# A graph network in two layers: the 196-step pass of the first layer written out in full, with its offsets loaded for seven steps at a time

## The chip, the cores and the metric

The kernel runs on one core of one Trainium2 chip. The metric is the device time of one execution in microseconds (us); less is better. A core has five engines that work on their own instruction streams and meet through semaphores: PE (TensorE, matrix products; its weight loads are shown apart as PEld), DVE (VectorE), ACT (ScalarE), POOL (GpSimd) and SP (SyncE, which here only issues transfers). A letter q behind an engine's name (DVEq) marks work of its sequencer: waits, register arithmetic, and loads of registers from memory.

## The reference

6250 nodes with 64 features, 200000 edges sorted by their target node, two layers and a layer norm after each. Cut to what matters:

```python
def _L0_gnn_ref(z, e, src, dst):              # first layer
    zmax = jnp.max(z, axis=-1, keepdims=True)
    e0, e1 = e[:, 0, :], e[:, 1, :]
    q = GAMMA * zmax[src] * e1 + e0
    sum_q = segment_sum(q, dst, num_segments=n)
    sum_ac = segment_sum(e1, dst, num_segments=n)
    z_new = BETA * z + (1.0 - BETA) * sum_q / (sum_ac + 1e-06)
    deg = segment_sum(ones, dst, num_segments=n)
    return jnp.where(deg[:, None] > 0, z_new, z)

def _L1_gnn_ref(x, Wq, Wk, Wv, Wout, edge_index):   # second layer: attention
    s = einsum('hef,hef->eh', Q[:, receiver], K[:, sender]) * scale
    alpha = softmax of s over the edges of each receiver
    out = mean over heads of segment_sum(alpha * V[:, sender], receiver)
    return x + out @ Wout

x = layernorm(x + _L0_gnn_ref(x, edge_attr, src, dst))
x = layernorm(x + _L1_gnn_ref(x, Wq, Wk, Wv, Wout, stack([src, dst])))
```

## The kernel before, in words

The first layer reads all edge data once (102 MB) and goes through the edges in NS = 196 steps of 1024 edges. Since the edges are sorted by target, the targets of 512 edges lie close together, in a window of W = 24 nodes that begins at an offset known only at run time. The offsets (two for each step) stand in the first words of the on-chip table `visits`, of which partition 0 holds them one after another, so those of step t are the 32-bit words 2t and 2t + 1. In a step the engines do this:

- ACT (L1023) and PE (L1228, L1234) find the table value of each edge's source node: PE makes distances and, with a table, the lanes; DVE multiplies them with a one-hot mask (L688).
- DVE builds the one-hot of the targets inside the window (L664), sums the products (L694) and makes the mask for the next step (L668).
- POOL weighs the one-hot (L450), adds up the degrees (L464, L467) and adds them to `present` at the two offsets (L469, L471).
- PE multiplies the edge data with the weighed one-hots (L1243); these are the sums of the step. Two steps later DVE adds them to the accumulator `acc` at the two offsets (L673, two calls a step). After the last step `last_sums` does so for the last two.
- SP loads the edge data seven steps ahead (L335), and the source codes for PE (L328).

PE takes its work in order: lanes of a step, then the sums of the step before (these wait for POOL), then distances for a later one. DVE and POOL must know the offsets as register values. Both load them with a register load on their own sequencer, four words for two steps, in every even step: DVE at L683, for the steps t - 2 and t - 1, and POOL at L459, for t and t + 1. The loads are instructions of the engine's own stream, so nothing behind them starts before they are done.

The pass stands in an outer loop over passes, whose count is known only at run time; in these runs it is one. Inside it each engine has first HEAD = UN = 28 steps written out, and then a loop of 28 written-out steps (UN) that runs six times. So each engine goes back to the head of its loop five times in a pass, at the beginning of steps 56, 84, 112, 140 and 168. In the head the step's number is known when the program is built, in the loop it is computed from the loop's register. SP has the last 28 steps written out as well.

The second layer follows (L1346 to L1416 on PE): POOL gathers rows of the first layer's result, and the other engines make the attention of 391 chunks of 512 edges.

Of the kernel before, what the change touches and what calls it, by code (L numbers as in the profile page):

```python
# [22 lines left out]
def gnn_resnorm_kernel(nc, x, src, dst, edge, Wq, Wk, Wv, Wout, out):  # L23
# [17 lines left out]
    NS = -(-E // SC)  # L41
    TAIL = (E - (NS - 1) * SC) // CPP
    S1 = 7
    UN = 28
    HEAD = UN
    RQ = 7
    W = 24
# [7 lines left out]
    NC = -(-NCH // S2) * S2  # L55
    NBL = NC // S2
    EPAD = NC * CH
    TP_ = NC // CPP
    assert NS % UN == 0 and UN % S1 == 0 and UN % (4 * RQ) == 0 and 0 < TAIL <= P and (E - (NS - 1) * SC) % CPP == 0 and NC % CPP == 0
    assert NS * SC == EPAD and 2 * TP_ == NS and (NCH - H2) % U2 == 0 and NBL > SB and E - FULL * CH > 0 and (E - FULL * CH) % CPP == 0 and 2 * W <= D and TP_ % 16 == 2 and NS % 4 == 0  # L60
# [5 lines left out]
    with ctx:  # L66
        def sb(name, shape, dt=F32):
            return ctx.enter_context(nc.sbuf_tensor(name, shape, dt))
# [15 lines left out]
        AN = NPAD + 2 * W  # L84
# [26 lines left out]
        visits = sb("visits", [1, 7 * NC + 4], I32)  # L111
# [9 lines left out]
        present = O[:, 0:AN]  # L121
# [161 lines left out]
        def _(sp):  # L283
# [42 lines left out]
            def load_rows(g, slot):  # L326
                for q in range(4):
                    sp.dma_start(rows[slot][q * QT:q * QT + 3, :].rearrange("r (u e) -> r u e", u=2),  # L328
                                 codes_dram[:, bass.ds(g * 4 * SC, 4 * SC)].rearrange("r (u q e) -> r u q e", u=2, q=4)[:, :, q, :]).then_inc(lr1[slot], 16)
# [12 lines left out]
            def load_step(t, k, i):  # L342
                seg0, pair0 = sp.snap(segs, min_val=0), sp.snap(pairs, min_val=0)
                if not (isinstance(t, int) and t < S1):
                    sp.wait_ge(seg_done, seg0 + (t - S1 + 3))
                load_edges(t, k % S1)
                g = (k + 11) // 4
                if k % 4 == 1 and not (isinstance(t, int) and t + 11 > NS + 3):
                    if g >= RQ:
                        sp.wait_ge(b_done, pair0 + (2 * (g - RQ) + 2 + (0 if i is None else i * (UN // 2))))  # L350
                    load_rows(g + (0 if i is None else i * (UN // 4)), g % RQ)

# [3 lines left out]
            with sp.Fori(0, sp.value_load(visits[0:1, 7 * NC:7 * NC + 1], min_val=1, max_val=300)):  # L356
# [5 lines left out]
                for t in range(HEAD):  # L362
                    load_step(t, t, None)
                if NS > 2 * UN:
                    with sp.Fori(0, (NS - 2 * UN) // UN) as i:
                        for k in range(UN):
# [41 lines left out]
        def _(pool):  # L408
# [31 lines left out]
            pool.wait_ge(s_rel, 1)  # L440
            pool.memset(present, 0.0).then_inc(s_pres0, 1)

            lo_p = [pool.alloc_register(f"low{q}") for q in range(4)]
            pcc = pool.alloc_register("superchunk")
            over = pool.alloc_register("pass_over")
            pool.reg_mov(pcc, 1)
# [2 lines left out]
            def weighed(buf, z):  # L449
                return pool.tensor_tensor(buf[:, :, W:2 * W], buf[:, :, 0:W], z[:, :].unsqueeze(2).broadcast_to([P, SJ, W]), ALU.mult)  # L450

            def present_step(t, k):

                h2 = part[:, 0:4 * W].rearrange("p (h j w) -> p h j w", h=2, j=2)
                h1 = part[:, 4 * W:6 * W].rearrange("p (h w) -> p h w", h=2)
                hot4 = hz[k % 2].rearrange("p (h j) w -> p h j w", h=2)
                vv = pool.snap(pcc, min_val=1)
                if k % 2 == 0:
                    pool.load(lo_p, visits[0:1, bass.ds(t * 2, 4)])  # L459
                oa, ob = (present[:, bass.ds(pool.snap(r, min_val=0, max_val=AN - W), W)] for r in lo_p[k % 2 * 2:k % 2 * 2 + 2])  # L460
                pool.wait_ge(hot_done, vv)
                pool.wait_ge(zm_done, vv)
                weighed(hz[k % 2], zm[k % 4]).then_inc(hz_done, 1)
                pool.tensor_tensor(h2, hot4[:, :, 0:2, 0:W], hot4[:, :, 2:4, 0:W], ALU.add).then_inc(deg_read, 1)  # L464
                pool.wait_ge(deg_read, vv + 2)
                pool.wait_ge(deg_done, vv)
                pool.tensor_tensor(h1, h2[:, :, 0, :], h2[:, :, 1, :], ALU.add).then_inc(summed, 1)  # L467
                pool.wait_ge(summed, vv)
                pool.tensor_tensor(oa, oa, h1[:, 0, :], ALU.add).then_inc(deg_t, 1)  # L469
                pool.wait_ge(deg_t, vv)  # L470
                pool.tensor_tensor(ob, ob, h1[:, 1, :], ALU.add).then_inc(deg_done, 1)  # L471
                pool.reg_add(pcc, pcc, 1)
# [47 lines left out]
            for c in range(NCH):  # L520
                b, k = c // S2, c % S2
# [16 lines left out]
        def _(dve):  # L538
# [49 lines left out]
            low = wide[:, c4:2 * c4]  # L588
# [62 lines left out]
            link(dve.tensor_scalar(odd, odd, row_j[D:96, 1:2], None, ALU.add))  # L651


            lo_d = [dve.alloc_register(f"low{q}") for q in range(4)]
            tc = dve.alloc_register("superchunk")
            over = dve.alloc_register("pass_over")
            dve.reg_mov(tc, 1)
# [2 lines left out]
            def rel_of(t):  # L660
                return rel[:, bass.ds(t, 1), :].rearrange("p s j -> p (s j)")

            def hots(out, r):
                return dve.tensor_tensor(out, win_rel[:, :].unsqueeze(1).broadcast_to([P, SJ, W]),  # L664
                                         r.unsqueeze(2).broadcast_to([P, SJ, W]), ALU.is_equal)
# [7 lines left out]
                return dve.tensor_tensor(o, o, ps[:, h * 2 * W:(h + 1) * 2 * W].rearrange("p (q w) -> p q w", q=2), ALU.add)  # L673

            def lows(k):
                return [dve.snap(r, min_val=0, max_val=AN - W) for r in lo_d[k % 2 * 2:k % 2 * 2 + 2]]

            def sums_step(t, k):

                sums_of = not (isinstance(t, int) and t < 2)  # L680
                vv = dve.snap(tc, min_val=1)
                if sums_of and k % 2 == 0:
                    dve.load(lo_d, visits[0:1, bass.ds(t * 2 - 4, 4)])  # L683
                if sums_of:
                    la, lb = lows(k)
                dve.wait_ge(z_done, vv)
                dve.wait_ge(hi_done, vv)
                dve.tensor_tensor(picked[k % 2].rearrange("p (j w) -> p j w", j=SJ), psZ[k % 2][:, 0:SJ * LANES].rearrange("p (j w) -> p j w", j=SJ),  # L688
                                  hi_hot[k % 2].rearrange("p (w j) -> p j w", j=SJ), ALU.mult).then_inc(sel_done, 1)
                dve.wait_ge(seg_done, vv)  # L690
                dve.wait_ge(deg_read, vv)
                hots(hz[k % 2][:, :, 0:W], rel_of(t)).then_inc(hot_done, 1)
                dve.wait_ge(hot_done, vv)
                dve.tensor_reduce(zm[k % 4][:, :], picked[k % 2].rearrange("p (j w) -> p j w", j=SJ), AX_X, ALU.add).then_inc(zm_done, 1)  # L694
                if sums_of:
                    add_sums(la, psG[k % 2], 0).then_inc(half_added, 1)
                hi_hots(t + 1, (k + 1) % 2)
                if sums_of:
                    dve.wait_ge(half_added, vv)
                    add_sums(lb, psG[k % 2], 1).then_inc(add_done, 1)  # L700
                dve.reg_add(tc, tc, 1)  # L701

            def last_sums(k, vv):
                la, lb = lows(k)
                dve.wait_ge(seg_done, vv)
                dve.wait_ge(add_done, vv)
                add_sums(la, psG[k % 2], 0).then_inc(half_added, 1)
                dve.wait_ge(half_added, vv)
                add_sums(lb, psG[k % 2], 1).then_inc(add_done, 1)
# [11 lines left out]
            with dve.Fori(0, dve.value_load(fewest, min_val=1, max_val=300)):  # L721
                for t in range(HEAD):
                    sums_step(t, t)
                if NS > HEAD:
                    with dve.Fori(0, (NS - HEAD) // UN) as i:
                        for k in range(UN):
                            sums_step(i * UN + (HEAD + k), HEAD + k)
                dve.load(lo_d, visits[0:1, NC - 4:NC])
                v0 = dve.snap(tc, min_val=1)
                v1, v2 = dve.snap(v0 + 1, min_val=1), dve.snap(v0 + 2, min_val=1)  # L730
                now = dve.snap(over, min_val=1)
                last_sums(0, v0)
                last_sums(1, v1)
                dve.wait_ge(add_done, v2)
                dve.sem_inc(s_passd, 1)
                dve.wait_ge(s_passp, now)
                dve.tensor_scalar(visits[0:1, 0:NC], visits[0:1, 0:NC], float(W), float(AN - W), ALU.add, ALU.min)
                dve.tensor_scalar(rel[:, :, :].rearrange("p s j -> p (s j)"), rel[:, :, :].rearrange("p s j -> p (s j)"), -float(W), None, ALU.add).then_inc(s_moved, 1)
                dve.wait_ge(s_moved, now)
                dve.sem_inc(s_pass, 1)  # L740
                dve.reg_add(over, over, 1)
# [737 lines left out]
```

## Time and profile before

| | us |
|---|---|
| median of three runs | 3317.71 |
| lowest, highest of the runs | 3314.49, 3319.2 |
| the profiled execution | 3310.69 |
| its span, first to last instruction | 3308.5 |

The rows come from the profiled execution. Its times in the rows are us from the beginning of its span. The runs were timed apart from it.

### The profile page before, as it was taken

The numbers are of one execution on the slowest core, as the hardware profiler recorded it, in microseconds if no ns is written. First come the engines' busy times: TensorE is split into PE (matmuls) and PEld (weight loads), VectorE is DVE, ScalarE is ACT, GpSimd is POOL, SyncE is SP. The second block draws the span as 40 slices with busy tenths as digits, with TensorE's granted clock in tenths as the row PEclk, the third lists the DMA queues.
The fourth block names the chain that finished last, engine by engine and source line by source line (L and its number), as shares of the span: only waits on it lengthen the run. The fifth ranks groups of instructions, "written<-read, shape, count | busy, mean of one in ns | idle before, by whom it ended". The sixth has DMA issues, their size and how long they took to land.

```text
span 3308.5 us, 65825 instructions
## 1 busy us (share of the span) xinstructions
PE 2355.4 (71%) x18911; PEld 1731.2 (52%) x18912; DVE 1775.6 (54%) x6022; ACT 1311.4 (40%) x3789; POOL 1882.1 (57%) x2644
## 2 busy tenths in 40 slices
PE   3777777747676766766777777787777677777765
PEld 2666666725454544544545555554545455455444
DVE  7887777844444444444444444444444444444448
ACT  2544444343343433433434333333434333333433
POOL 3666666745556565665555656566665565556540
PEclk9999888665656566565655555655555555555668
DMA  4666666211111111111111111111111111111100
GB/s 136 211 199 198 193 196 195 53 21 29 34 29 36 35 29 36 36 29 35 35 28 35 29 34 29 35 36 30 35 36 28 34 36 27 33 28 36 28 16 21
DMA packets 175708, 196.91 MB, mean 60 GB/s; under 512 B 95203, under 2 KB 97939, under 8 KB 173265
## 3 DMA queue, kind: packets, MB, share of 16 engines
q1 hardware_dynamic: 125078, 138.90, 15.2%
q0 software_dynamic: 50048, 51.35, 8.3%
q8 instruction: 231, 3.78, 0.5%
q14 instruction: 351, 2.88, 0.3%
HBM read 184.87 MB, written 5.25 MB: 57 GB/s over the span
## 4 chain that ended last, share of the span: by engine, by line
PE 28%; another core or an unknown queue 22%; issue 22%; DVE 17%; ACT 6%; DVEq 4%; ACTq 1%; DMA 0%; POOL 0%; SPq 0%; POOLq 0%
PE psS L1406 8%; PE psV L1365 6%; PE psM L1365 5%; PE psT L1360 4%; DVE O L815 2%; DVE XS L664 2%; DVE big L673 1%; DVE nm_old L897 1%; ACT XT L1098 1%; DVE l_st L812 1%; PE psN L1355 1%; DVEq L683 1%; PE psX L1355 1%; DVEq L701 1%
## 5 line engine op out<-in xcount | busy, mean ns | idle before, releaser
L527 POOL DMA_INDIRECT XS<-x_dram,dst_bs x1564 | 1479.8, 946 | 1060.5 <-DVE O L815 578.5
L1365 PE MATMUL psV<-XS,PT 128*128 128x64 f32 x1568 | 334.1, 386 | 321.5 <-issue 213.6
L884 DVE TENSOR_REDUCE rmax<-psS 128x1 f32<-128x512 f32 x391 | 270.5, 692 | 544.3 <-remote 478.9
L1365 PE MATMUL psM<-XS,dst_bs 128*128 128x64 f32 x1560 | 334.4, 389 | 251.3 <-issue 149.8
L1365 PEld LDWEIGHTS psV<-XS,PT 128*128 128x128 f32 x1568 | 318.8, 301 | 357.1 <-issue 229.7
L1406 PE MATMUL psS<-XT,Ubuf 96*128 96x512 f32 x522 | 472.5, 1005 | 21.1 <-issue 9.4
L812 DVE SCALAR_TENSOR_TENSOR l_st<-l_st,alpha,rsum 64x1 f32 x782 | 169.8, 217 | 580.0 <-remote 443.6
L1365 PEld LDWEIGHTS psM<-XS,dst_bs 128*128 128x128 f32 x1560 | 322.7, 305 | 279.2 <-issue 163.8
L1142 ACT COPY PT<-psT 128x512 f32<-128x512 f32 x196 | 114.7, 585 | 643.7 <-remote 548.5
L1142 ACT COPY dst_bs<-psT 128x512 f32<-128x512 f32 x195 | 114.1, 585 | 517.3 <-remote 418.1
L1406 PE MATMUL psS<-dst_bs,Ubuf 96*128 96x512 f32 x260 | 236.3, 1009 | 9.4 <-issue 6.2
L1360 PE MATMUL psT<-ident,dst_bs 128*128 128x128 f32 x780 | 189.9, 391 | 17.8 <-ACT dst_bs L1132 15.7
L1360 PE MATMUL psT<-ident,Pm 128*128 128x128 f32 x784 | 194.3, 398 | 8.3 <-ACT Pm L1132 7.8
L1132 ACT ACTIVATE dst_bs<-psS,cur 128x512 f32<-128x512 f32 x195 | 134.0, 687 | 166.3 <-DVE cur L900 109.5
L1132 ACT ACTIVATE Pm<-psS,cur 128x512 f32<-128x512 f32 x196 | 134.7, 687 | 154.8 <-DVE cur L900 112.6
L1355 PEld LDWEIGHTS psN<-ident,XS 128*128 128x128 f32 x390 | 82.5, 214 | 213.6 <-issue 213.6
L1355 PEld LDWEIGHTS psX<-ident,XS 128*128 128x128 f32 x392 | 84.8, 217 | 208.5 <-issue 208.2
L450 POOL TENSOR_TENSOR XS<-XS,zm 128x192 f32<-128x192 f32 x196 | 115.5, 589 | 135.2 <-DVE zm L694 123.2
L806 DVE TENSOR_SCALAR XT<-big,win_ids 32x512 f32<-32x512 f32 x269 | 133.3, 496 | 72.5 <-issue 71.4
L1023 ACT ACTIVATE dst_bs<-psA,code_c 128x512 bf16<-128x512 f32 x98 | 67.3, 687 | 240.8 <-PE psT L1228 239.8
L1360 PEld LDWEIGHTS psT<-ident,Pm 128*128 128x128 f32 x784 | 150.4, 229 | 13.2 <-ACT Pm L1132 11.5
L1360 PEld LDWEIGHTS psT<-ident,dst_bs 128*128 128x128 f32 x780 | 144.5, 223 | 24.6 <-ACT dst_bs L1132 19.8
(276 smaller groups left out, 4347.6 us busy)
## 6 DMA issues: line engine op xcount, KB each, us to landing
big<-in_edge_attr_2x SPq DMA_DIRECT2D x195, 512.0 KB, 4.1
big<-dst_turned SPq DMA_DIRECT2D x49, 512.0 KB
XS<-x_dram,dst_bs POOLq DMA_INDIRECT x1564
O<-codes_dram SPq DMA_DIRECT2D x200, 6.0 KB
x_dram<-x SPq DMA_DIRECT2D x12, 128.0 KB, 2.0
out<-big SPq DMA_DIRECT2D x12, 128.0 KB
codes_dram<-O SPq DMA_DIRECT2D x3, 384.0 KB
big<-in_src SPq DMA_DIRECT2D x1, 768.0 KB
```

The costliest lines, as they stand in the source:

```text
L450: return pool.tensor_tensor(buf[:, :, W:2 * W], buf[:, :, 0:W], z[:, :].unsqueeze(2).broadcast_to([P, SJ, W]), ALU.mult)
L527: pool.indirect_dma_start(xs(k, j), None, x1_dram, bass.IndirectOffsetOnAxis(ap=idx2[b % SB][:, k * CPP + j:k * CPP + j + 1], axis=0)).the ...
L806: dve.tensor_scalar(t[D:96, :], dst_b[J // S2 % SB][:, J % S2 * CH:(J % S2 + 1) * CH], ids, None, ALU.not_equal).then_inc(s, 1)
L812: dve.scalar_tensor_tensor(out=ls, in0=ls, scalar=al[half], in1=rs[half], op0=ALU.mult, op1=ALU.add)
L884: dve.tensor_reduce(rmax[:, q:q + 1], psSc[q][:, :], AX_X, ALU.max)
L1023: last = act.activation(near[k % 2][:, h * CH:(h + 1) * CH], psD[k % 2][h][:, :], ACT.Relu, bias=code_c[:, 3:4], scale=-1.0)
L1132: act.activation(Pms[a][:, :], psSc[a][:, :], ACT.Exp, bias=cur[:, a:a + 1], accum_out=rsum[:, a:a + 1]).then_inc(exp_done, 1)
L1142: act.copy(PTs[a][:, :], psT[:, :]).then_inc(pt_done, 1)
L1355: last = pe.transpose(psXc[b][:, j * P:(j + 1) * P], two, ident[:, :])
L1360: last = pe.transpose(ps[:, j * P:(j + 1) * P], probs[:, j * P:(j + 1) * P], ident[:, :])
L1365: last = pe.matmul(ps, pt[:, j * P:(j + 1) * P], xs(k, j), start=(j == 0), stop=(j == CPP - 1))
L1406: pe.matmul(psSc[1 - a][:, :], Ubuf[1 - a][:, :], XT[(J - 1) % 3][:, :], start=True, stop=True).then_inc(s_done, 1)
```

## The change

UN becomes NS, so that HEAD is 196: on each engine all 196 steps of the pass are written out, the inner loop is gone (the conditions `NS > HEAD` and `NS > 2 * UN` are false), and every address that came from the loop's register becomes a constant. The outer loop over passes stays. With LG = 7, DVE and POOL have 14 registers for offsets in place of 4 and load 14 words in every seventh step: POOL in the steps 0, 7, 14, ..., 189, DVE in the steps 2, 9, 16, ..., 191, each 28 times a pass. The load that DVE did for the last two sums, after the last step, is gone, since their offsets came with the load of step 191.

```diff
-    UN = 28
+    UN = NS
+    LG = 7
     HEAD = UN
...
-            lo_p = [pool.alloc_register(f"low{q}") for q in range(4)]
+            lo_p = [pool.alloc_register(f"low{q}") for q in range(2 * LG)]
...
-                if k % 2 == 0:
-                    pool.load(lo_p, visits[0:1, bass.ds(t * 2, 4)])
-                oa, ob = (present[:, bass.ds(pool.snap(r, min_val=0, max_val=AN - W), W)] for r in lo_p[k % 2 * 2:k % 2 * 2 + 2])
+                if t % LG == 0:
+                    pool.load(lo_p, visits[0:1, t * 2:t * 2 + 2 * LG])
+                oa, ob = (present[:, bass.ds(pool.snap(r, min_val=0, max_val=AN - W), W)] for r in lo_p[t % LG * 2:t % LG * 2 + 2])
...
-            lo_d = [dve.alloc_register(f"low{q}") for q in range(4)]
+            lo_d = [dve.alloc_register(f"low{q}") for q in range(2 * LG)]
...
             def lows(k):
-                return [dve.snap(r, min_val=0, max_val=AN - W) for r in lo_d[k % 2 * 2:k % 2 * 2 + 2]]
+                return [dve.snap(r, min_val=0, max_val=AN - W) for r in lo_d[k % LG * 2:k % LG * 2 + 2]]
...
-                if sums_of and k % 2 == 0:
-                    dve.load(lo_d, visits[0:1, bass.ds(t * 2 - 4, 4)])
+                if sums_of and (t - 2) % LG == 0:
+                    dve.load(lo_d, visits[0:1, t * 2 - 4:t * 2 - 4 + 2 * LG])
                 if sums_of:
-                    la, lb = lows(k)
+                    la, lb = lows(t - 2)
...
-                dve.load(lo_d, visits[0:1, NC - 4:NC])
...
-                last_sums(0, v0)
-                last_sums(1, v1)
+                last_sums(NS - 2, v0)
+                last_sums(NS - 1, v1)
```

## Rows read from the trace of the kernel before

**Rows 1.** Busy time by stretch: head, loop, return to the loop's head, second layer.
```profile
core 0: us, PE busy (x) PEld busy (x) DVE busy (x) ACT busy (x) POOL busy (x), PEclk, DMA share, GB/s
92.00:136.00 44.00, 35.53 (x1024) 30.55 (x1020) 39.31 (x108) 22.75 (x36) 29.28 (x88) 1.00 0.71 218
140.00:205.00 65.00, 51.96 (x1493) 44.69 (x1490) 56.59 (x155) 32.24 (x52) 42.70 (x129) 1.00 0.69 214
205.00:219.00 14.00, 9.13 (x174) 8.11 (x176) 6.84 (x20) 4.42 (x8) 5.85 (x18) 0.64 0.42 125
730.00:3230.00 2500.00, 1802.96 (x6382) 1256.12 (x6381) 1154.13 (x4415) 972.96 (x3171) 1449.37 (x1532) 0.59 0.16 32
```

**Rows 2.** DVE in order of time: the beginning of the pass, steps 0, 2 and 3.
```profile
64.84 0.86 DVE L688 TENSOR_TENSOR Pm<-psV,PmX 128x392 f32<-128x392 f32 x1 [6.24 <-PE psV L1234]
...
70.38 0.86 DVE L688 TENSOR_TENSOR Pm<-psV,PmX 128x392 f32<-128x392 f32 x1 [1.36 <-PE psV L1234]
...
73.36 0.88 DVE L688 TENSOR_TENSOR PT<-psX,PmX 128x392 f32<-128x392 f32 x1 [0.75 <-PE psX L1234]
```

**Rows 3.** DVE in the head: three successive steps, 10 to 12.
```profile
91.33 0.89 DVE L688 TENSOR_TENSOR Pm<-psV,PmX 128x392 f32<-128x392 f32 x1 [0.44 <-issue]
...
93.61 0.87 DVE L688 TENSOR_TENSOR PT<-psX,PmX 128x392 f32<-128x392 f32 x1
...
96.31 0.88 DVE L688 TENSOR_TENSOR Pm<-psV,PmX 128x392 f32<-128x392 f32 x1 [0.45 <-issue]
```

**Rows 4.** DVE at the end of the loop: steps 193 to 195 and the last sums.
```profile
590.04 0.87 DVE L688 TENSOR_TENSOR PT<-psX,PmX 128x392 f32<-128x392 f32 x1
...
592.84 0.88 DVE L688 TENSOR_TENSOR Pm<-psV,PmX 128x392 f32<-128x392 f32 x1 [0.55 <-issue]
...
595.11 0.87 DVE L688 TENSOR_TENSOR PT<-psX,PmX 128x392 f32<-128x392 f32 x1
...
599.14 0.55 DVE L673 TENSOR_TENSOR big<-big,psM 128x48 f32 x2 [1.79 <-issue]
600.19 0.55 DVE L673 TENSOR_TENSOR big<-big,psN 128x48 f32 x2 [0.49 <-DVE big L673]
```

**Rows 5.** DVE at the first return to the loop's head, steps 55 to 58.
```profile
205.28 0.87 DVE L688 TENSOR_TENSOR PT<-psX,PmX 128x392 f32<-128x392 f32 x1
...
211.71 0.86 DVE L688 TENSOR_TENSOR Pm<-psV,PmX 128x392 f32<-128x392 f32 x1 [4.18 <-PE psV L1234]
...
216.04 0.86 DVE L688 TENSOR_TENSOR PT<-psX,PmX 128x392 f32<-128x392 f32 x1 [2.11 <-PE psX L1234]
...
219.04 0.88 DVE L688 TENSOR_TENSOR Pm<-psV,PmX 128x392 f32<-128x392 f32 x1 [0.76 <-PE psV L1234]
```

**Rows 6.** PE at the second return to the loop's head.
```profile
287.32 1.16 PE L1234 MATMUL psV<-table,dst_bs 128*128 128x49 bf16 x24 [3.90 <-issue]
288.41 0.94 PE L1243 MATMUL psN<-XS,big 128*64 128x24 f32 x13
```

**Rows 7.** DVE in the head: step 18 and the beginning of 19.
```profile
111.25 0.89 DVE L688 TENSOR_TENSOR Pm<-psV,PmX 128x392 f32<-128x392 f32 x1 [0.44 <-issue]
...
113.61 0.20 DVE L673 TENSOR_TENSOR big<-big,psM 128x48 f32 x1 [0.22 <-issue]
113.87 0.89 DVE L688 TENSOR_TENSOR PT<-psX,PmX 128x392 f32<-128x392 f32 x1
```

**Rows 8.** Register loads and register arithmetic, by line: ns min/median/max, first and last start.
```profile
L683 DVEq TENSOR_LOAD <-visits x97: 339/344/371, 68.3 to 592.3; - x97
L683 DVEq ALU_OP  x6: 40/40/40, 136.2 to 522.9; - x6
L673 DVEq FUSED_REGOPS  x392: 57/57/77, 71.6 to 600.4; - x196
L459 POOLq TENSOR_LOAD <-visits x98: 314/320/344, 59.0 to 594.0; - x98
L728 DVEq TENSOR_LOAD <-visits x1: 1453/1453/1453, 597.3 to 597.3; - x1
```

**Rows 9.** PE's last sums of the pass.
```profile
597.66 1.73 PE L1243 MATMUL psN<-XS,big 128*64 128x24 f32 x32 [1.13 <-POOL XS L450]
```

**Rows 10.** Waits in the loop between two returns, 145 to 200: total, times, longest.
```profile
POOL XS L450 <- DVE zm L694: 8.0, 15, 0.7
DVE Pm L688 <- issue: 5.5, 10, 0.5
```

## Prediction

> **What bounds the kernel now.** I read the busy time by stretch first [rows 1]. In the pass of the first layer DVE is busy 56.59 of 65.00 us (87%), PE 51.96, POOL 42.70, and PE has its high clock level (1.00 of 2.4 GHz) except around a return to the loop's head, where the mean is 0.64. The second layer, 2500 of 3308.5 us, is untouched by the change; POOL's gathers and the chain behind them set its pace. So only the 530 us of the pass can move.
>
> Next I read DVE in order of time, since it is the fullest, by the starts of L688, the first instruction of a step. A step without a register load ends 2.27 to 2.28 us after it began, in the head and in the loop alike, and leaves no wait of note in front of the next L688 [rows 3, 4]. A step that begins with a load comes 2.70 us after the one before in the head and 2.80 in the loop, with 0.44 or 0.55 us of idle time marked "issue": DVE waits for nothing but its own sequencer, which is in the load [rows 3, 4]. The reader is to see that the load stands openly on the path, while PE and POOL have room: POOL's first instruction of a step still waits for DVE in 15 of some 22 steps (55 us) of the stretch, 8.0 us in all [rows 10].
>
> Third, the returns to the loop's head [rows 5, 6]. At the first one the steps are 6.43, 4.33 and 3.00 us apart, where 2.79, 2.27 and 2.79 would be regular. PE stood for 3.90 us at the second one with nothing to wait for but its instructions, and then ran at its lower clock level for some steps (24 lane products in 1.16 us). The first steps of the head, which PE runs through without a jump, show no such stop.
>
> **Balance of the pass now.** From L688 of step 0 (64.84) to that of step 195 (595.11) are 530.3 us [rows 2, 4]. 195 steps of 2.27 are 442.7. The start takes 1.7 more than that: 73.36 - 64.84 - 3 x 2.27, in waits for PE [rows 2]. There are 97 loads [rows 8]; the first is hidden in the start, 12 in the head cost 2.70 less 2.28 = 0.42 each, 84 in the loop 2.79 less 2.27 = 0.52 each: 5.0 + 43.7 = 48.7. Two small stops in the head cost 0.35 each (one is step 18, 2.62 us long with a wait of 0.22 "issue" before its last addition [rows 7]): 0.7. What is left, 530.3 - 442.7 - 1.7 - 48.7 - 0.7 = 36.5, belongs to the five returns and the entry, 7.3 for each return. The first alone is 5.9 by its rows, so that is the right size.
>
> **The change part by part.** *The returns go:* -36.5. They are on the path, since DVE itself waits in them. What they give back is bounded below by the fetching of straight code: the small stops of the head, two in 28 steps, would be 14 in 196, 4.9 us in place of 0.7, so +4.2 (bounds 0 and 4.2; inside the loop I see none).
>
> *Addresses that become constants:* the register arithmetic goes, which shows only as 0.52 against 0.42 at a load; it is in the 48.7. Elsewhere it costs nothing now: DVE's 2.27 us of work covers it, the step being equally long in the head.
>
> *The 97 small loads go:* -48.7. POOL's 98 go too, at 0.32 each [rows 8]; they lie in POOL's waits for DVE, so I count nothing.
>
> *28 loads of 14 words come, on DVE:* 28 x P. P is the unknown that decides. The trace has only loads of four words, each at a multiple of four words: 0.344 us [rows 8], of which 0.42 less 0.344 = 0.08 more shows on the path. Lower bound: 14 words cost what four do, P = 0.42. Nearest rows above: one load of four words after the last step took 1.453 us [rows 8], so P = 1.53 if something like it happens regularly. Upper bound: 14 single transfers, each at the full 0.344: P = 4.9. In between: a load has its handling and its trips to memory. For the handling I take one register instruction of each kind on DVE, 0.040 + 0.057 [rows 8], and one trip for four words: 0.344 - 0.097 = 0.25 (an estimate). Then 14 words in fours are four trips, 1.10, P = 1.18; 14 words one by one are 0.097 + 14 x 0.25 = 3.60, P = 3.68. Which of the two? The words of the new loads begin at 14m: for every even m that is a multiple of four words as now, for every odd m it lies two words beside one, which no load of the trace does. I take it as likeliest that the words come together only where they lie as in the loads that I can see: 14 loads at 1.18 and 14 at 3.68, 68.0 in all, 2.43 in the mean.
>
> *28 loads of 14 words on POOL:* POOL's stands at step 7m before the weighing of that step. Behind it waits PE with the sums of step 7m, and behind those in PE's order the lanes of step 7m + 2, for which DVE waits at the beginning of that step. But there DVE is in its own load, of the same words, for about as long. So the two stalls lie on each other and I count POOL's at nothing; without that cover it would be up to another 28 x 2.43 = 68.
>
> *The load after the last step goes:* PE's last sums end at 597.66 + 1.73 = 599.39 [rows 9], and the additions that need them began at 600.19, held up by the load of 1.453 and two additions behind it [rows 4, 8]. They can begin at about 599.5: -0.6.
>
> *Transfers:* at the head's pace the DMA engines are 71% busy with 218 GB/s [rows 1]; a pass of 515 us needs 102 MB / 515 us = 198 GB/s. No bound.
>
> **Sum.** -36.5 + 4.2 - 48.7 - 0.6 + 28 P = -81.6 + 28 P. With 68.0 for the loads that is -13.6 us: the pass is shortened by the returns, and the loads cost more than before. The balance is at P = 2.91. The profiled execution (3310.69, its span 3308.5) lies 7 us below the median; I put the difference on the median: 3317.7 - 13.6 = 3304.1. With one trip at 0.21 to 0.29, the likeliest case's own range is 3294 to 3315.
>
> **The rivals.** *Words come in fours wherever they lie:* 28 x 1.18 = 33.0, -48.6, 3269. For it: nothing in the trace says that position matters. Against it: all loads of the trace are laid on multiples of four. If the loads even cost only 0.42, -69.8, 3248; against that speaks that three more trips would be free.
>
> *Every word by itself:* a load of 14 takes the slow way always, since 14 is not a multiple of four: 28 x 3.68 = 103.0, +21.4, 3339. It is slower than now from P = 2.91 on. For it: 14 words are no whole number of fours. Against: nothing direct. The Trainium skill, "Runtime: NRT & Kernel Launch", section "Instruction fetch mechanics", states about 200 ns for each register of a load, in bulk too. The row for four words, 0.344 us, lies well below the 0.8 that this gives, so the trace does not agree for loads laid like those; by it a load of 14 would be an estimated 2.8 us, and the sum about -1.0 us, no change.
>
> *PE's clock falls at the long loads:* a stall of 3.6 us on DVE and POOL leaves PE idle nearly as long as the 3.90 us of a return [rows 6], after which it ran at the lower level and DVE lost another 2.3 us in the two steps behind the wait (2.06 + 0.21, [rows 5]) up to 7.3 - 3.6 = 3.7; I take 3.0. At the 14 long loads: +42, so +28.4, 3346. Against it: PE has POOL's late sums and the lanes to do within the stall, and short waits leave the clock at 1.00 [rows 1].
>
> *The change does not remove the stops:* straight code has to be fetched as well. The head speaks against it: 28 steps straight on with stops of 0.35 us only [rows 7].
>
> **How the numbers follow.** Likeliest case 0.42; fours everywhere 0.25, and the cheap load 0.05; every word by itself 0.13; the clock 0.10; stops that stay, or a second layer that shifts by its code lying elsewhere, 0.05 (within some 10 us of now). 0.2% (6.6 us) is about what a measurement of this kernel can tell from no change. The likeliest case is beyond it in 0.7 of its range: faster 0.30 + 0.29 = 0.59, same 0.12 + 0.04 = 0.16, slower 0.25. The range for 8 in 10 leaves out the cheap load and the ends of the fours and of the clock case: 3262 to 3345.
>
> **What would show it.** In the profile after: L688 of DVE 2.27 us apart in six steps of seven and no wait of 4 us at steps 56, 84, 112, 140, 168; 28 loads on L683's successor with 14 words, in two groups near 1.1 and 3.6 us by turns; POOL's loads alike, and DVE's wait at step 7m + 2 no longer than its own load; PE's clock at 1.00 through the pass; L688 of step 0 to step 195 in about 517 us. Loads all near 1.1 us, or all near 3.6, or a clock at the lower level after the loads, would each make the prediction wrong in the way of its rival.

## Result: the changed kernel is slower, and its profile

The changed kernel takes 3353.21 us (median of 10 runs) against 3316.99 us for the kernel before in the same sitting: ratio 1.0124, 95% interval 1.0098 to 1.0151. The forecast was 3304.1 us and "faster". The profiled execution took 3353.85 us with a span of 3352.1. Lines of the changed kernel carry numbers one higher than before up to the end of the step's code: L689 is now the first DVE instruction of a step, L684 DVE's load, L460 POOL's.

From L689 of step 0 (64.71) to that of step 195 (633.60) are 568.9 us, where 530.3 were. What comes after step 195 went from 2713.4 to 2718.5 us. So the loss is in the pass. Busy time by stretch, for the whole pass and for 18 us around one load, answers to [rows 1]:

```profile
core 0: us, PE busy (x) PEld busy (x) DVE busy (x) ACT busy (x) POOL busy (x), PEclk, DMA share, GB/s
64.71:633.60 568.89, 453.17 (x11280) 395.49 (x11280) 431.26 (x1167) 247.89 (x389) 334.47 (x972) 0.85 0.60 185
...
448.00:466.00 18.00, 14.36 (x295) 12.47 (x293) 10.81 (x30) 6.32 (x10) 9.09 (x28) 0.66 0.50 162
```

DVE has the same work to do, 431 us. PE does the same matmuls at a mean granted clock of 0.85 over the pass (0.93 before, with its five returns). Now the register loads of both engines, the counterpart of [rows 8], in ns (min/median/max):

```profile
L684 DVEq TENSOR_LOAD <-visits x28: 1312/2256/3180, 68.2 to 618.5; - x28
L460 POOLq TENSOR_LOAD <-visits x28: 1264/2228/3178, 59.0 to 615.3; - x28
```

The median lies between two groups of 14, on DVE one near 1.32 us and one near 3.18 us, which take turns: groups that begin at a multiple of four words are fast, the others slow, as the prediction had it, at 1.10 and 3.60. The forms that were forecast are there, and still the pass grew. DVE in order of time around one long load (step 135 is the third row), to be read against [rows 3]:

```profile
449.62 0.87 DVE L689 TENSOR_TENSOR PT<-psX,PmX 128x392 f32<-128x392 f32 x1 [0.25 <-PE psX L1234]
...
451.87 0.84 DVE L689 TENSOR_TENSOR Pm<-psV,PmX 128x392 f32<-128x392 f32 x1
...
458.72 0.85 DVE L689 TENSOR_TENSOR PT<-psX,PmX 128x392 f32<-128x392 f32 x1 [4.64 <-PE psX L1234]
...
461.72 0.85 DVE L689 TENSOR_TENSOR Pm<-psV,PmX 128x392 f32<-128x392 f32 x1 [0.78 <-PE psV L1234]
...
465.26 0.85 DVE L689 TENSOR_TENSOR PT<-psX,PmX 128x392 f32<-128x392 f32 x1 [1.32 <-PE psX L1234]
...
467.94 0.89 DVE L689 TENSOR_TENSOR Pm<-psV,PmX 128x392 f32<-128x392 f32 x1 [0.47 <-PE psV L1234]
```

Three things are to be seen. The step with the load comes 6.85 us after the one before, not 2.27 + 3.68. The three steps behind it come after 2.99, 3.54 and 2.69 us. And far from any load, steps without one are no longer 2.27 us apart throughout: every second one takes 2.50, with 0.25 us of waiting for PE's lanes (psX), which was not there before. The chain of work that ended last says where the time at the load is, in order of time (start, us, what):

```profile
451.26 3.02 POOLq L460
454.41 0.10 issue
454.51 0.52 POOL XS L451
455.08 1.95 PE psN L1243 x32
457.03 0.53 PE psA L1228
457.57 1.11 PE psX L1234 x24
458.69 1.88 PE psM L1243 x32
460.57 1.11 PE psV L1234 x24
```

POOL's load comes first, then the weighing, then PE without a gap: its sums take 1.95 us and the lanes 1.1 us. PE had stood idle for 3.55 us ahead of them (last row below). Two steps earlier, at the high level, the same two took what the first rows show:

```profile
447.40 1.14 PE L1243 MATMUL psN<-XS,big 128*64 128x24 f32 x32 [0.65 <-POOL XS L451]
...
448.79 0.78 PE L1234 MATMUL psX<-table,dst_bs 128*128 128x49 bf16 x24
...
455.08 1.95 PE L1243 MATMUL psN<-XS,big 128*64 128x24 f32 x32 [3.55 <-POOL XS L451]
```

At the lower level a step is 1.88 + 1.11 = 2.99 us of PE, or 3.52 with the distances of every second step: the intervals 2.99 and 3.54 of DVE. For some steps behind a long load, PE is the bound.

### The profile page after: what moved, and what is told of

It reads as the page before. It is cut to its first block, busy times and chain, and to the rows that moved or that the text cites. A ratio compares the mean times of both kernels' runs of the same rounds, so it can differ in the third digit from the quotient of the medians.

```text
span 3352.1 us, 64574 instructions
## 1 busy us (share of the span) xinstructions
PE 2406.0 (72%) x18911; PEld 1777.4 (53%) x18912; DVE 1773.6 (53%) x6022; ACT 1311.5 (39%) x3789; POOL 1889.7 (56%) x2643
## 4 chain that ended last, share of the span: by engine, by line
PE 31%; another core or an unknown queue 23%; issue 18%; DVE 15%; ACT 6%; DVEq 3%; POOL 2%; POOLq 2%; ACTq 1%; DMA 0%; SPq 0%
PE psS L1406 7%; PE psV L1365 5%; PE psM L1365 4%; PE psT L1360 4%; PE psN L1243 3%; DVE O L815 2%; PE psX L1234 2%; PE psM L1243 1%; DVE nm_old L897 1%; POOLq L460 1%; ACT XT L1098 1%; DVE l_st L812 1%; DVE rmax L884 1%; DVE XS L665 1%
## 5 line engine op out<-in xcount | busy, mean ns | idle before, releaser
L1243 PE MATMUL psN<-XS,big 128*64 128x24 f32 x3136 | 134.3, 242 | 82.2 <-POOL XS L451 82.2
L1243 PEld LDWEIGHTS psN<-XS,big 128*64 128x64 f32 x3136 | 121.2, 163 | 91.7 <-POOL XS L451 90.2
```

The costliest lines, as they stand in the source:

```text
L1243: last = pe.matmul(ps[q * D:(q + 1) * D, h * 2 * W:h * 2 * W + n], e_sb[slot][:, h, c, q * D:(q + 1) * D], buf[:, j, 0:n], start=(c == 0), ...
```

## Experiments

Theory 1, formed on these rows: the loads cost what was lost. A load of fourteen words is slow by where it begins; it stops a ring of DVE, POOL and PE, on either engine; PE's clock falls at the stop; and between loads the ring itself (4.77 us for two steps) has taken DVE's place as the bound. The written-out code is free. Theory 2: the written-out code costs the time. Theory 3: every second load is slow for something else that takes turns with it, not for its place in the table.

These kernels ran on three chips, each beside the kernel before. On one of them (the four kernels from DVE's long loads alone to DVE's load alone moved) the kernel before took 3360.78 us, where it took 3316.3 on the others; what comes after the pass is 40 to 60 us longer there. So the table goes by the ratio to the kernel before and by the pass (first DVE instruction of step 0 to that of step 195, in the profiled execution).

| kernel | pass, us | PE clock in the pass | median, us | ratio (95%) |
|---|---|---|---|---|
| before | 530.3 | 0.93 | 3316 to 3361 | 1 |
| changed | 568.9 | 0.85 | 3353.21 | 1.0124 (1.0098 to 1.0151) |
| written out, loads as before | 491.5 | 1.00 | 3282.11 | 0.9901 (0.9873 to 0.9928) |
| loop kept, loads of fourteen | 599.4 | 0.82 | 3382.13 | 1.0207 (1.0173 to 1.0240) |
| changed, all loads at multiples of four words | 525.3 | 0.92 | 3304.12 | 0.9972 (0.9953 to 0.9992) |
| long loads on POOL alone | 575.3 | 0.84 | 3355.02 | 1.0117 (1.0091 to 1.0144) |
| long loads on DVE alone | 570.2 | 0.85 | 3389.59 | 1.0085 (1.0054 to 1.0115) |
| eight words every four steps | 489.5 | 1.00 | 3321.85 | 0.9891 (0.9863 to 0.9919) |
| written out, four words, load moved on both | 469.8 | 1.00 | 3295.14 | 0.9799 (0.9769 to 0.9829) |
| the same, moved on DVE alone | 470.0 | 1.00 | 3297.53 | 0.9827 (0.9795 to 0.9860) |
| written out, DVE's four words two words off | 570.0 | 0.81 | 3348.23 | 1.0097 (1.0070 to 1.0125) |
| loop kept, load moved on both | 504.6 | 0.94 | 3287.43 | 0.9913 (0.9886 to 0.9941) |
| written out, eight words, load moved on both | 470.9 | 1.00 | 3252.06 | 0.9808 (0.9782 to 0.9835) |
| fourteen at multiples of four, load moved on both | 503.6 | 0.94 | 3277.48 | 0.9887 (0.9853 to 0.9921) |

**Written out alone.** Against the changed kernel:

```diff
-    LG = 7
+    LGP, LGD = 2, 2
...
+                dve.load(lo_d, visits[0:1, NC - 4:NC])
                 v0 = dve.snap(tc, min_val=1)
```

> The pass written out as in the changed kernel, but with the old loads of four words every two steps. Theory 1 (the loads of fourteen words cost it: those two words off a multiple of four take 3.2 us and the others 1.3 us, POOL's load is paid for beside DVE's, and the clock falls at the long ones; the written-out code itself is free): the five returns and the small stops at the loop's end go, so the pass is 530.3 - 32 = 498 us and the time near 3285 us (3275 to 3297). Theory 2 (the written-out code costs the time, through its length or through what it shifts in the second layer): the pass is no shorter than 530 us and the time 3317 us or more.

Measured: pass 491.5 us (6.5 less than I expected), ratio 0.9901. Theory 2 falls. Around step 140, where the kernel before returned to the loop's head, DVE goes on in its rhythm, and PE keeps its high level:

```profile
408.69 0.86 DVE L689 TENSOR_TENSOR Pm<-psV,PmX 128x392 f32<-128x392 f32 x1 [0.80 <-issue]
...
415.95 0.88 DVE L689 TENSOR_TENSOR PT<-psX,PmX 128x392 f32<-128x392 f32 x1
...
418.64 0.88 DVE L689 TENSOR_TENSOR Pm<-psV,PmX 128x392 f32<-128x392 f32 x1 [0.45 <-issue]
...
420.91 0.87 DVE L689 TENSOR_TENSOR PT<-psX,PmX 128x392 f32<-128x392 f32 x1
```
```profile
64.76:556.27 491.51, 398.02 (x11280) 343.48 (x11280) 432.20 (x1166) 248.08 (x389) 327.01 (x971) 1.00 0.70 214
```

The pass is 38.8 us shorter. 84 loads that made a step of the loop 0.52 us longer (2.79 against 2.27) make it 0.42 longer with constant addresses (2.69), which is 8.4 us; the other 30.4 are the returns, less the stops of straight code. Those stops are there and regular: steps 8, 40, 72, 104, 136, 168 and 19, 51, 83, 115, 147, 179 each begin some 0.36 us later than their neighbours would have it (step 136 is the first row above, 0.80 of waiting in place of 0.45), 4.3 us in all (the prediction had 4.9 in all, 4.2 more than before). The Trainium skill, "Runtime: NRT & Kernel Launch", section "Instruction fetch mechanics", says that a taken branch to code outside the window that the engine holds breaks the sequential prefetch and stalls it, and names this as one reason why kernels prefer full unrolling. The 30.4 us agree with it in kind; that the stop is the fetching of code is not shown by a run of its own.

**The loads alone, loop kept.**

```diff
-    UN = NS
-    LG = 7
+    UN = 28
+    LGP, LGD = 7, 7
...
-                    pool.load(lo_p, visits[0:1, t * 2:t * 2 + 2 * LG])
+                    pool.load(lo_p, visits[0:1, bass.ds(t * 2, 2 * LGP)])
...
-                    dve.load(lo_d, visits[0:1, t * 2 - 4:t * 2 - 4 + 2 * LG])
+                    dve.load(lo_d, visits[0:1, bass.ds(t * 2 - 4, 2 * LGD)])
```

> The loop of 28 steps kept, with the loads of fourteen words on DVE and POOL. Theory 1: the loads alone cost what the changed kernel lost and the 32 us that it gained, about 71 us, less what a load shares with a return to the loop's head: pass 585 to 602 us, time 3370 to 3390 us. Theory 2: the loads are not what costs, and the pass gains what the prediction had for them or nothing: 517 to 530 us, time 3303 to 3317 us.

Measured: pass 599.4 us, 69.1 more than before, ratio 1.0207. The loads cost 69 us in the loop and 568.9 - 491.5 = 77 us in straight code; the two halves of the change, one good and one bad, add up to within 8 us.

**Every load at a multiple of four words.** The odd groups are read, on DVE and on POOL alike, from a copy that begins at one; DVE makes it once ahead of the pass.

```diff
+        odd_sevens = visits[0:1, 6 * NC:7 * NC - 14]
+
+        def seven(m):
+            return 14 * m if m % 2 == 0 else 6 * NC + 14 * (m - 1)
...
-                    dve.load(lo_d, visits[0:1, t * 2 - 4:t * 2 - 4 + 2 * LG])
+                    dve.load(lo_d, visits[0:1, seven((t - 2) // 7):seven((t - 2) // 7) + 2 * LGD])
...
+            link(dve.tensor_copy(odd_sevens, visits[0:1, 14:NC]))
```

> The changed kernel, with the fourteen words of every odd group read from a copy of the table that begins at a multiple of four words; number, size and place of the loads stay. Theory 1: all 28 loads of each engine take 1.3 us; the 14 steps with a load of 3.2 us, 4.57 us over the usual, become like the others (1.58 us over), 42 us less, and the clock stays up behind them, some 14 to 30 us more: pass 497 to 513 us, time 3282 to 3297 us. Theory 3 (every second load is slow for something that alternates with it, as the code that is being fetched, and not for its position in the table): the loads still alternate between 1.3 and 3.2 us, the pass stays at 569 us, the time at 3353 us.

Measured: the 28 loads all take about 1.32 us on DVE and 1.27 on POOL. Theory 3 falls: position makes the 3.18.

```profile
L688 DVEq TENSOR_LOAD <-visits x28: 1312/1316/1340, 68.6 to 577.9; - x28
```

The pass is 525.3 us, 43.6 less than in the changed kernel but 12 over the upper end of what I expected, and 34 more than with small loads. The reason is a clock that doesn't stay up. Step 135, of a short load now, still came after 5.18 us, 2.98 of them a wait for PE:

```profile
425.92 0.84 DVE L693 TENSOR_TENSOR Pm<-psV,PmX 128x392 f32<-128x392 f32 x1
...
431.10 0.85 DVE L693 TENSOR_TENSOR PT<-psX,PmX 128x392 f32<-128x392 f32 x1 [2.98 <-PE psX L1240]
...
434.09 0.89 DVE L693 TENSOR_TENSOR Pm<-psV,PmX 128x392 f32<-128x392 f32 x1 [0.78 <-PE psV L1240]
```
```profile
427.45 1.95 PE L1249 MATMUL psN<-XS,big 128*64 128x24 f32 x32 [1.90 <-POOL XS L455]
```

PE had idled 1.90 us for POOL and then ran its sums in 1.95 us, so at the lower level. The mean over the pass is 0.92.

This run also gives the price of a fall by itself, since at loads of one length the clock falls at some and not at others. The rows are PE's sums at the loads of steps 93 and 121, after waits of the same length:

```profile
315.34 1.14 PE L1249 MATMUL psN<-XS,big 128*64 128x24 f32 x32 [1.66 <-POOL XS L455]
...
389.54 1.95 PE L1249 MATMUL psN<-XS,big 128*64 128x24 f32 x32 [1.67 <-POOL XS L455]
```

Of the twelve loads ahead of the odd steps 23 to 177, five leave the clock at 1.00, and the seven steps from the one before the load take 18.31 us in the mean (18.07 to 18.66). At the other seven it falls, and they take 19.90 (19.72 to 20.11). So a fall costs 1.6 us here, about as much as the load itself adds (18.31 against 16.70, seven steps at half of 4.77), and the seven falls together are 11 us, about the 12 by which the pass is over my upper end.

**Long loads on one engine only.** First on POOL, DVE with its four words:

```diff
-    LG = 7
+    LGP, LGD = 7, 2
```

> Written out, POOL with loads of fourteen words every seven steps, DVE with its old four words every two. If POOL's loads lie under DVE's work, as the prediction had it: the pass is that of the kernel written out alone, about 498 us, time 3285 us. Theory 1 (POOL's load holds TensorE's sums, and these hold DVE): each of the 14 loads of 3.2 us shows at DVE by 1 to 3 us and brings the clock down for some steps, so that the pass is 515 to 550 us, time 3302 to 3337 us.

Measured: pass 575.3 us, 83.8 over written out alone, outside what I expected, on the far side. The cover that the prediction named, DVE's own long load, is gone here, and DVE's ordinary work is none: DVE waits 4.31 us at the step where POOL's load of 3.0 us (chain) comes through POOL's weighing and PE's late, slow sums.

```profile
464.70 0.87 DVE L689 TENSOR_TENSOR PT<-psX,PmX 128x392 f32<-128x392 f32 x1 [4.31 <-PE psX L1235]
```
```profile
457.25 3.00 POOLq L460
...
460.49 0.52 POOL XS L451
...
461.05 1.95 PE psN L1244 x32
```

Then on DVE, POOL with its four words:

```diff
-    LG = 7
+    LGP, LGD = 2, 7
```

> Written out, DVE with loads of fourteen words every seven steps, POOL with its old four words every two; the mirror image of the kernel where POOL alone has the long loads (pass 575 us). If DVE's own loads are what costs, by the sum of the prediction with the measured lengths: 491.5 (written out alone) - 97 x 0.44 + 28 x (2.25 + 0.08) = 514 us, time 3305 us. Theory 1 (a long load on either engine stops the ring of DVE, POOL and TensorE and brings the clock down behind it): 14 x (3.2 + some 1.5 for slow steps) + 14 x 1.0 on a base between 467 and 485 us: 540 to 570 us, time 3330 to 3360 us.

Measured: pass 570.2 us, at the upper edge of Theory 1 and 56 us from the sum by lengths. The chain around one long load shows the order: DVE's load, one step, then POOL and PE, which had run empty and are at the lower level.

```profile
457.22 3.08 DVEq L684
...
462.37 0.61 POOL XS L451
...
463.01 1.95 PE psN L1243 x32
464.97 0.53 PE psA L1228
...
465.51 1.11 PE psX L1234 x24
466.63 1.88 PE psM L1243 x32
468.51 1.13 PE psV L1234 x24
```

Either engine's long loads alone make the pass 570 to 575 us, and both together make it 568.9. So the part of Theory 1 by which POOL's long loads cost something beside DVE's is wrong: they add nothing to the pass when DVE has long loads too, as the prediction had said.

**Eight words every four steps:**

```diff
-    LG = 7
+    LGP, LGD = 4, 4
```

> Written out, both engines with loads of eight words every four steps, each beginning at a multiple of four words: 49 loads. If a load is fetched four words at a time where it begins so, eight words take 0.6 to 0.7 us. Theory 1: a base of 2.385 us a step (467 us, the steps between loads of the kernel with all fourteen words at multiples of four) and 49 loads that cost between their length and 1.0 us each: pass 499 to 516 us, time 3290 to 3307 us, so longer than with four words every two steps (3282 us). The rival, that fewer loads are cheaper as long as none is off a multiple of four: below 491 us and 3282 us.

Measured: a load of eight words takes 0.597 us on DVE. Pass 489.5 us, against 491.5 with four words: my 499 to 516 was too dear, and the rival's "below 491" holds by 2 us, which is inside the intervals of the ratios. Half as many loads, each with a wait of 0.70 in place of 0.45, and a 0.25 us wait for PE between them: nothing gained. PE's clock stays at 1.00.

**Loads moved behind the first instruction of the step.** Here DVE's sequencer loads while the engine is busy with L689's multiplication, and POOL's while it weighs; number and size as before.

```diff
                 weighed(hz[k % 2], zm[k % 4]).then_inc(hz_done, 1)
+                if k % LGP == 0:
+                    pool.load(lo_p, visits[0:1, t * 2:t * 2 + 2 * LGP])
...
                                   hi_hot[k % 2].rearrange("p (w j) -> p j w", j=SJ), ALU.mult).then_inc(sel_done, 1)
+                if sums_of and (k - 2) % LGD == 0:
+                    dve.load(lo_d, visits[0:1, t * 2 - 4:t * 2 - 4 + 2 * LGD])
```

> Written out, loads of four words every two steps as before, but on each engine behind the issue of the step's first instruction (0.88 us on DVE, 0.60 us on POOL), ahead of the first use of the offsets. Theory 1 (a load costs only what the engine's own running work doesn't cover, 0.34 us fits under it, and what is left is 4.77 us in two steps, from POOL and TensorE): pass 467 to 476 us, time 3257 to 3267 us. Rival (a load waits for its engine to be empty, or what sets 2.69 + 2.27 us is not the load): as written out alone, 491 us and 3282 us.

Measured: pass 469.8 us, ratio 0.9799. The loads take as long as ever (0.343 us on DVE), and no wait between steps ends with one. The steps are 2.23 and 2.54 us apart:

```profile
437.43 0.89 DVE L685 TENSOR_TENSOR PT<-psX,PmX 128x392 f32<-128x392 f32 x1 [0.25 <-PE psX L1235]
...
439.66 0.86 DVE L685 TENSOR_TENSOR Pm<-psV,PmX 128x392 f32<-128x392 f32 x1
...
442.20 0.87 DVE L685 TENSOR_TENSOR PT<-psX,PmX 128x392 f32<-128x392 f32 x1 [0.25 <-PE psX L1235]
```

and the chain between the first and the third of these is a closed ring of all three engines:

```profile
438.23 0.36 DVE XS L665
...
438.62 0.57 DVE zm L695
...
439.34 0.59 POOL XS L451
...
439.98 1.14 PE psN L1244 x32
441.12 0.32 PE psA L1229
...
441.44 0.73 PE psX L1235 x24
...
442.20 0.06 DVE PT L685
```

From 437.43 to 442.20 are 4.77 us: DVE's multiplication of one step, its one-hot of the targets and its reduction, POOL's weighing, PE's sums, distances and lanes, and the multiplication two steps later. With the load ahead of the step this ring had room (two steps took 4.96); without it, it is the bound. Then DVE's load alone moved, POOL's put back ahead of its step:

```diff
                 weighed(hz[k % 2], zm[k % 4]).then_inc(hz_done, 1)
-                if k % LGP == 0:
-                    pool.load(lo_p, visits[0:1, t * 2:t * 2 + 2 * LGP])
```

> As the last one, but only DVE's load is moved behind the first instruction; POOL's stays ahead of its step. If POOL's small load costs nothing (the prediction's claim, carried over): as the last one, 467 to 476 us. Theory 1 (POOL is as full as DVE, 2 x 2.27 us of its own chain and 0.42 us for the load): 4.9 us in two steps, pass 480 to 491 us, time 3271 to 3282 us, so most of what the move on DVE could bring is not seen.

Measured: pass 470.0 us. POOL's small loads cost nothing in their old place; Theory 1 was wrong there, and the prediction's nothing for them was right.

Next, eight words every four steps, moved on both engines:

```diff
-    LGP, LGD = 2, 2
+    LGP, LGD = 4, 4
```

> Written out, loads of eight words every four steps behind the step's first instruction. Theory 1 (0.60 us fits under 0.88 us on DVE and 0.57 us under 0.60 us on POOL, so that loads of neither size are on the path and 4.77 us in two steps is left): pass 468 to 472 us, as with four words moved the same way, ratio near 0.980. Rival (loads still cost there, only less than can be seen at DVE): half as many loads make the pass shorter than 465 us.

Measured: pass 470.9 us, ratio 0.9808. Loads of either size are off the path.

Then the loop of the kernel before, with its loads of four words moved on both engines:

```diff
-    UN = NS
+    UN = 28
...
-                    pool.load(lo_p, visits[0:1, t * 2:t * 2 + 2 * LGP])
+                    pool.load(lo_p, visits[0:1, bass.ds(t * 2, 2 * LGP)])
...
-                    dve.load(lo_d, visits[0:1, t * 2 - 4:t * 2 - 4 + 2 * LGD])
+                    dve.load(lo_d, visits[0:1, bass.ds(t * 2 - 4, 2 * LGD)])
```

> The kernel before, its loop of 28 steps kept, with the loads of four words moved behind the step's first instruction on both engines. If the loads and the returns to the loop's head are two separate costs: two steps take 4.77 us in place of 5.06 (4.98 in the head), some 27 us less, and the five stops of about 7.3 us stay: pass 500 to 506 us, ratio to the kernel before 0.990 to 0.993. Rival (the returns give the time back, because the engines run up to the bound of code and not of loads): pass 515 us or more, ratio above 0.995.

Measured: pass 504.6 us, ratio 0.9913: the returns and the loads are two separate costs. With the loads out of the way on both sides, the loop costs 504.6 - 469.8 = 34.8 us more than straight code. At step 140 the return stands as before:

```profile
427.55 0.84 DVE L685 TENSOR_TENSOR Pm<-psV,PmX 128x392 f32<-128x392 f32 x1 [4.24 <-PE psV L1235]
```

Then the fourteen words at multiples of four, moved on both engines (POOL's load and the copy as above):

```diff
-    LGP, LGD = 2, 2
+    LGP, LGD = 7, 7
...
+                if sums_of and (k - 2) % LGD == 0:
+                    dve.load(lo_d, visits[0:1, seven((t - 2) // 7):seven((t - 2) // 7) + 2 * LGD])
```

> Fourteen words every seven steps at multiples of four words, as in the kernel with all groups so placed, but behind the step's first instruction. Theory 1 (a load costs what the running instruction doesn't cover): DVE 1.32 - 0.88 = 0.44 us, POOL 1.27 - 0.60 = 0.67 us, of which the longer or both may be paid, 28 times over 467.5 us: pass 480 to 499 us, against 525.3 us with the loads ahead of the step; the clock stays up. Rival (a load of this size stops the ring wherever it stands): 515 us or more.

Measured: pass 503.6 us, a little beyond what I expected: 1.21 us for each load over 469.8. At most loads one step is longer by some 0.6 to 0.8 us, where the running instruction leaves 0.44 us of the load uncovered on DVE and 0.67 on POOL; but at some the clock falls still (mean 0.94), as at step 142, 4.55 us long.

**What a load costs by itself.** DVE's loads of four words, all moved two words off a multiple of four:

```diff
+        two_off = visits[0:1, 6 * NC + 2:7 * NC - 2]
...
-                    dve.load(lo_d, visits[0:1, t * 2 - 4:t * 2 - 4 + 2 * LGD])
+                    dve.load(lo_d, two_off[0:1, t * 2 - 4:t * 2 - 4 + 2 * LGD])
```

> The kernel written out alone, with DVE's loads of four words read from a copy of the table that lies two words off a multiple of four; POOL's stay. Theory 1 in its exact form (a load takes 0.09 us, 0.255 us for each four words that begin at a multiple of four, and 0.22 us for every other word by itself; worked out from loads of 0.342, 0.597, 1.316 and 3.18 us): 0.09 + 4 x 0.22 = 0.97 us a load, and 97 x 0.63 = 61 us more than written out alone: pass 545 to 556 us. Rival (a load takes one fetch for each block of four words that it touches, and fourteen words are slow for another reason): two fetches, 0.60 us, pass 512 to 520 us.

```profile
L685 DVEq TENSOR_LOAD <-visits x97: 959/962/995, 68.6 to 631.1; - x97
```
```profile
434.54 0.85 DVE L690 TENSOR_TENSOR Pm<-psV,PmX 128x392 f32<-128x392 f32 x1 [1.07 <-issue]
```

Measured: 0.962 us a load (0.97 expected; the rival had 0.60). The wait ahead of a step with a load is 1.07 us, 0.62 over that of written out alone, as expected; but the pass is 570.0 us, 17 more than the 97 x 0.63 that I expected, with PE's clock at 0.81 in the mean. Stops of 1 us at every second step bring it down here, where stops of 0.45 us (clock 1.00 in the mean) do not.

## Why the prediction was wrong, point by point

The measured balance of the profiled executions (span 3308.5 to 3352.1, +43.6), against the terms of the prediction:

| term | predicted | measured | from |
|---|---|---|---|
| returns go, small stops come | -36.5 + 4.2 | -30.4 | written out alone, less 84 x 0.10 |
| 97 small loads go | -48.7 | -30.1 | 8.4 of addresses, 491.5 - 469.8 = 21.7 of loads |
| 28 loads of fourteen | +68.0 | +99.1 | 568.9 - 469.8 |
| end of the pass | -0.6 | -1.3 | last additions end 4.4 us after step 195 began, 5.6 before |
| what comes after | 0 | +6.4 | remainder |

Two terms failed, and each by itself is enough to take the -13.6 of the forecast above zero: with the small loads put right and the rest as forecast the sum is +5.0, with the loads of fourteen put right and the rest as forecast it is +17.5.

- **Returns and straight code: right,** to within 3 us: -32.3 was forecast, and the loop costs 30.4 us more than straight code with the loads ahead of the step (addresses aside) and 34.8 with the loads out of the way.
- **"The 97 small loads go: -48.7": wrong by 19 us.** The step that failed is the reading that only DVE's work stands behind the load. 195 steps of 2.27 us is what DVE needs; the ring of 4.77 us for two steps is longer. I had read "PE and POOL have room" from POOL's waits of 8.0 us in 55 [rows 10]. These show that POOL has slack, not that the ring through DVE, POOL and PE has as much. Two steps took 5.06 us in the loop [rows 3, 4], so only 0.29 of the 0.52 us could come back. With this term put right the balance lies at P = 2.25 and not at 2.91, so that even the forecast P of 2.43 would not have made the kernel faster.
- **"28 x P", with P = 2.43: wrong by 31 us.** The lengths were nearly right: 14 x 1.32 + 14 x 3.18 with 0.08 each for what else shows are 65.2 us, 68.0 had been forecast, and the place in the table is what divides them. But a load costs more than its length, and the step that failed is the one that priced it so, with PE's clock at 1.00 behind it. P came out as 99.1 / 28 = 3.54. (With one trip at 0.29 us the forecast's own sum gives 3314.1, not 3315.)
- **The rival with the clock is what happened.** It had 3.0 us for each long load, at a chance of 0.10, and 3346 us. Mean over the long loads from step 16 on: the step of the load takes 6.72 us where 2.50 + 3.26 = 5.76 were due, and the three behind it 2.99, 3.00 and 2.43 in place of 2.27, 2.50 and 2.27; 2.34 us in all, 33 us for 14. PE's work at the lower level (2.99 and 3.52 us a step) matches those steps. The short loads take another 0.45 us each over their length by the same count, 6 us, so that the two come to 39 where the loads cost 33.9 over their length; the count takes in small stops that are there without the loads. I had argued against this rival that PE has POOL's late sums and lanes to do within the stall; PE had nothing to do for 3.55 us, since those wait for POOL, which waits in its own load. No run held the clock up with the long loads in place, so its share there is read from these rows; that a fall costs steps is shown at the loads of 1.32 us, with and without one in the same run (1.6 us each).
- **POOL's loads at nothing: right in the sum, though what was to show it did not come.** POOL's long loads alone cost 83.8 us (68 was the bound named), but beside DVE's they add nothing (568.9 us with both, 570.2 with DVE's alone). The prediction looked for a wait of DVE at step 7m + 2 no longer than its own load; it waits 4.64 us against 3.18, for POOL's load and PE's slow work behind it. With POOL's loads small that step is shorter (5.53 us in place of 6.85), and a later one longer (3.93 us).
- **Transfers no bound: right.** With the pass at 469.8 us the DMA engines were 72% busy and moved 224 GB/s, and the ring still set the pace.
- **Words one by one.** The 14 loads of 1.32 us speak against the rival of a slow way for every load of fourteen. Words off a multiple of four cost (3.18 - 0.962) / 10 = 0.222 us each, words in fours (0.597 - 0.342) / 4 = 0.064. The Trainium skill, "Runtime: NRT & Kernel Launch", section "Instruction fetch mechanics", states about 200 ns for each register of a load, in bulk too. The runs, which load from the on-chip table, agree with that for words off a multiple of four and not for words in fours.
- **What comes after the pass** differs by up to 17 us between the kernels profiled on chips where the kernel before takes some 3316 us (2707.8 to 2725.1), in no order that goes with the change. That stays open.

## What to carry to other kernels

Before counting what an instruction on the fullest engine costs, follow the ring of waits through all engines once around: its length, and not the fullest engine's work, is what is left when the instruction goes. A register load is best put behind the issue of a long instruction of its own engine, where 0.34 to 0.60 us cost nothing, and grouped only so that it begins at a multiple of four words and stays shorter than that instruction. A stop of one to three microseconds on an engine that feeds PE is to be priced with the steps at PE's lower clock level that can follow it: here 1.6 us at a load of 1.32 us, and some 2.3 at one of 3.18.

The version to keep is the pass written out, with four or eight words loaded behind the first instruction: 0.980 of the kernel before, and 0.969 of the changed kernel (0.9808 / 1.0124).

## What the runs showed of the hardware

- A register load of n words took 0.342 us (4), 0.597 (8) and 1.316 us (14) from a multiple of four words, and 0.962 (4) and 3.18 us (14) from two words off: 0.255 us for each four together, 0.22 for each word by itself, and some 0.09 for the rest, which gives each of the five to within 0.03 us. POOL's are 0.01 to 0.04 us shorter.
- PE's granted clock fell to its lower level at stops that the changed loads made: at 1.3 us loads in some cases, at all 14 loads of 3.2 us in the changed kernel, and in the run of 0.96 us loads too. With waits of 0.45 us at every second step or 0.70 at every fourth it stayed at 1.00 but for a dip at one step in each run. An idle time of 1.66 us on PE left it up once and one of 1.67 brought it down.
- Straight code of the pass stops DVE by 0.36 us at two steps in every 32. That these stops are the fetching of code is likely by their regularity and not shown.
- A register load issued behind a running instruction of its engine ran beside it: loads of 0.34 and 0.60 us behind an instruction of 0.88 us on DVE left a pass of 469.8 and 470.9 us, where the small loads ahead of the step had given 491.5.
